# A recurrent layer's new cell computed twice: into PSUM for its tanh, and into SBUF for the next step

## The diff under test

The new cell is computed by two DVE instructions with the same inputs. The first writes to columns 256 to 319 of the step's `G` bank, which no matmul of the steps uses, and releases the tanh, which now reads it there. The second writes to the place in `TC` that the cell had before and signals a new semaphore `c2s`, for which the next step's first DVE instruction waits.

```diff
@@ names of semaphores
-... ab c2 tc ...
+... ab c2 c2s tc ...
@@ scalar: cell(c, t)
                 c.wait(act, s["c2"], S, t + 1)
-                act.activation(tc[:, :], TC[(t + 1) % 2][:, 3, :], ACT.Tanh, scale=0.5).then_inc(s["tc"], 1)
+                act.activation(tc[:, :], Gb[t % 2][:, 4 * HB:5 * HB], ACT.Tanh, scale=0.5).then_inc(s["tc"], 1)
@@ vector: step(c, t)
                 c.wait(v, s["tg"], S, t + 1)
-                c.wait(v, s["c2"], S, t)
+                c.wait(v, s["c2s"], S, t)
                 v.scalar_tensor_tensor(out=AB[:, :, :], in0=TC[t % 2][:, 0:2, :], scalar=1.0, in1=TC[t % 2][:, 2:4, :],
                                        op0=ALU.add, op1=ALU.mult).then_inc(s["ab"], 1)
                 c.wait(v, s["ab"], S, t + 1)
+                v.scalar_tensor_tensor(out=Gb[t % 2][:, 4 * HB:5 * HB], in0=AB[:, 1, :], scalar=0.5, in1=AB[:, 0, :],
+                                       op0=ALU.mult, op1=ALU.add).then_inc(s["c2"], 1)
                 v.scalar_tensor_tensor(out=TC[(t + 1) % 2][:, 3, :], in0=AB[:, 1, :], scalar=0.5, in1=AB[:, 0, :],
-                                       op0=ALU.mult, op1=ALU.add).then_inc(s["c2"], 1)
+                                       op0=ALU.mult, op1=ALU.add).then_inc(s["c2s"], 1)
                 c.wait(v, s["tc"], S, t + 1)
                 c.wait(v, s["to"], S, t + 1)
```

More of the change, by code:

```diff
@@ L2478, in lstm_phase @@
         REP_AT = 2 * S
-        names = ("w setup_v raw_in st mv rstd shift0 shift xn xt_pe xt g go tg to ab c2 tc h ht lgp lg "
+        names = ("w setup_v raw_in st mv rstd shift0 shift xn xt_pe xt g go tg to ab c2 c2s tc h ht lgp lg "
                  "gate repp gs inc part u done tot totp fin outs").split()
```

## The program it belongs to

```python
x_proj = einsum('btd,gd->btg', x, W_ih) + b_ih + b_hh
def step(carry, xp):
    h, c = carry
    i, f, g, o = split(xp + h @ W_hh.T, 4, axis=-1)
    c = sigmoid(f) * c + sigmoid(i) * tanh(g)
    h = sigmoid(o) * tanh(c)
    return (h, c), h
```

## Baseline

| what | value |
|---|---|
| median of 3 runs | 4435.55 us |
| time of the profiled execution | 4431.37 us |
| its span | 4429.5 us |
| PE busy | 3978.7 us (90%) |
| DVE busy | 3492.4 us (79%) |
| ACT busy | 2881.1 us (65%) |
| first and last start of the cell's tanh | 2946.9 and 4351.7 us |
| granted PE clock in 3000 to 4350 us | 1.00 |

### Its profile

The page is one execution under the profiler, slowest core; times in us unless marked ns, Lnnn a source line. Parts: engine busy times, 40 slices in busy tenths (PEclk is TensorE's granted clock), DMA queues, the critical chain, the costliest instruction groups (busy, mean ns, idle before and its releaser), DMA issues. The chain is left out here.

```text
span 4429.5 us, 143416 instructions
## 1 busy us (share of the span) xinstructions
PE 3978.7 (90%) x55570; PEld 2862.1 (65%) x55713; DVE 3492.4 (79%) x9562; ACT 2881.1 (65%) x7050; POOL 1199.0 (27%) x1032
## 2 busy tenths in 40 slices
PE   7999999996999999999997999978888888888882
PEld 4666666653666666666665877767777777777772
DVE  6999999995898889889886888856666666666666
ACT  6999999995888888888885767743333333333330
POOL 4777777862222222222222111000000000000000
PEclk9999999998999999999998999999999999999996
DMA  2222222211000000000002443311121111111115
GB/s 67 79 76 74 77 61 74 77 53 36 25 25 30 30 20 30 30 20 30 30 15 76 145 135 134 128 52 39 36 43 37 43 37 42 39 40 41 38 38 166
DMA packets 327038, 251.03 MB, mean 57 GB/s; under 512 B 172888, under 2 KB 291032, under 8 KB 324312
## 3 DMA queue, kind: packets, MB, share of 16 engines
q1 hardware_dynamic: 324824, 233.40, 18.2%
q10 hardware_dynamic: 1536, 8.39, 0.7%
HBM read 157.27 MB, written 67.12 MB: 51 GB/s over the span
## 5 line engine op out<-in xcount | busy, mean ns | idle before, releaser
L2578 PE MATMUL lstm_G_psum<-next_Whh,lstm_HT 128*32 128x192 f32 x8192 | 439.8, 333 | 238.6 <-DVE lstm_HT L2710 238.6
L2649 ACT ACTIVATE lstm_TC<-lstm_G_psum 128x192 f32<-128x192 f32 x512 | 169.6, 331 | 656.6 <-PE lstm_G_psum L2578 656.6
L1565 ACT ACTIVATE ssm_EX<-ssm_Z_psum,ssm_tok 128x256 f32<-128x256 f32 (+1 forms) x1024 | 371.7, 423 | 156.1 <-PE ssm_Z_psum L1396 86.3
L2570 PE MATMUL lstm_G_psum<-next_Wih,lstm_XT 128*32 128x192 f32 x8192 | 428.1, 327 | 0.0
L2578 PEld LDWEIGHTS lstm_G_psum<-next_Whh,lstm_HT 128*32 128x32 f32 x8192 | 214.4, 109 | 321.1 <-DVE lstm_HT L2710 287.9
L2697 DVE SCALAR_TENSOR_TENSOR lstm_AB<-lstm_TC 128x128 f32<-128x128 f32 x512 | 149.9, 293 | 310.0 <-ACT lstm_TC L2649 307.8
L616 ACT ACTIVATE g_PR<-g_S,g_nmax 128x512 f32<-128x512 f32 x512 | 368.7, 723 | 4.8 <-DVE g_nmax L751 4.8
L758 DVE COPY g_PT<-g_PT_psum 128x512 f32<-128x512 f32 x512 | 344.3, 683 | 25.4 <-PE g_PT_psum L485 20.6
L607 ACT ACTIVATE g_relu<-g_Z_psum,g_src 128x512 f32<-128x512 f32 x512 | 346.5, 684 | 19.3 <-PE g_Z_psum L478 19.3
L2872 POOL TENSOR_SCALAR lstm_rstd<-lstm_mv 128x4 f32<-128x4 f32 x32 | 7.2, 226 | 1277.8 <-DVE lstm_mv L2691 1277.8
L751 DVE CUSTOM_DVE_ANT_0 g_S<-g_Z_psum,g_relu 128x512 f32<-128x512 f32 x512 | 345.1, 683 | 8.8 <-ACT g_relu L607 7.3
(11 more groups left out here) (307 smaller groups left out, 10873.8 us busy)
## 6 DMA issues: line engine op xcount, KB each, us to landing
g_ADJ<-in_adj SPq DMA_DIRECT2D x64, 1024.0 KB, 7.4
x<-g_XO SPq DMA_DIRECT2D x64, 512.0 KB, 5.3
g_X<-in_x SPq DMA_DIRECT2D x32, 512.0 KB, 4.3
ssm_X<-x SPq DMA_DIRECT2D x32, 512.0 KB, 3.8
x<-ssm_OUT SPq DMA_DIRECT2D x32, 512.0 KB, 2.8
g_X<-x SPq DMA_DIRECT2D x32, 512.0 KB, 4.3
lstm_U<-x SPq DMA_DIRECT2D x128, 128.0 KB, 3.5
lstm_V<-lstm_U SPq DMA_DIRECT2D x128, 128.0 KB, 3.2
```

Source lines behind the costliest of these rows:

```text
L1565: ins = act.activation(EX[h % NE][:, col:col + n], Zb[c][:, i * CHUNK:i * CHUNK + n], ACT.Exp, bias=tok[b.slot][:, i, c, h:h + 1])
L2570: pe.matmul(bank[32 * j:32 * (j + 1), 0:n], XT[c.slot][:, kc, :, t], Wih[:, kc, j, first:last], start=False, stop=False, skip_group_check= ...
L2578: ins = pe.matmul(bank[32 * j:32 * (j + 1), 0:last - first], HT[t % 2][:, 32 * kc:32 * (kc + 1)], Whh[:, kc, j, first:last], start=False, ...
L2649: act.activation(TC[t % 2][:, 0:3, :].rearrange("p g e -> p (g e)"), Gb[t % 2][:, 0:IFG], ACT.Tanh).then_inc(s["tg"], 1)
```

## Timing with the edit

The kernel needs nearly the same time, 0.23% less.

| | before | after |
|---|---|---|
| median | 4434.75 us (16 runs) | 4424.06 us (16 runs) |
| range of the runs | 4428.7 to 4440.34 | 4421.2 to 4428.65 |
| ratio to before, 95% interval | | 0.9977 [0.9969, 0.9984] |
| time of the profiled execution, its span | 4431.37, 4429.5 us | 4422.55, 4420.8 us |
| DVE busy | 3492.4 us | 3558.2 us |

What follows compares the result with a forecast made beforehand. The chain of gates, cell, tanh and hidden state through ACT and DVE was taken to bound the stage. Saving 37 - 17 = 20 ns in 512 steps gives 10 us, from 4435.6 to 4425 us, range 4413 to 4439.

Steps and rivals of the forecast that it cites:

- The bound: The chain through ACT and DVE, not PE, sets each of 512 steps; each nanosecond saved per step is worth 0.51 us.
- The read of PSUM: The tanh of the cell reads PSUM instead of SBUF, 219 ns instead of 256: 37 ns a step saved.
- The write to PSUM: DVE writes the cell that releases the tanh to PSUM: 17 ns a step lost, bounded by 0 and 33 ns.
- The second cell: DVE's second computation of the cell, 0.23 us, barely fits its 0.32 us wait for the tanh, shortened by 37 ns.
- The sum: 37 - 17 = 20 ns a step, times 512 is 10 us, from 4435.6 us to 4425 us.

## Looking back

### Why the prediction came out

The main cause of the 10.7 us is the tanh's source: the tanh of the new cell, a link of the chain that sets each step, takes 223 ns with its input in PSUM and 256 ns with it in SBUF. With only this read moved to PSUM the kernel took 4415.95 us against 4432.94 us of the kernel before, a ratio of 0.9964 [0.9950, 0.9977]; there the cell is not written to where the tanh reads, so the tanh sees zeros, while its duration (224 ns) and the other links stay those of the changed kernel. With the cell computed twice and all of it in SBUF the kernel took 4432.24 us, 0.9997 [0.9988, 1.0006], no change. Of the 33 ns, 7 go to the write of the cell to PSUM; 21 to 30 ns are left in 14 of the 16 steps of a chunk.

Point by point:

- The bound. It was said that the chain of ACT and DVE sets each of the 512 steps and that each nanosecond saved is worth 0.51 us. **This step failed in two of 16 steps.** Where PE turns the next chunk's inputs (0.66 us of transposes), it has no idle time and sets the pace: 2716 and 2739 ns a step before, 2723 and 2740 after. The gain of the chain appears there as earlier data that wait for PE. A nanosecond is worth 0.45 us (14 steps x 32 chunks), not 0.51. The profile before had it to be read. This row of its waits (engine, line, releaser: us in total, times, longest us) says that PE waited for the transposed hidden state 448 times, which is 14 x 32, and not 512:

```profile
PE lstm_G_psum L2578 <- DVE lstm_HT L2710: 238.6, 448, 4.4
```

- The read of PSUM. 37 ns were expected, from the output gate's tanh with 219 ns. It was 33. That gate's tanh follows another instruction at once, and the cell's tanh follows a wait; whether that makes the 4 ns was not tried.
- The write to PSUM. The estimate was 17 ns, the middle between nothing and the 33 ns that a copy out of PSUM took more than one in SBUF. **This term was mis-sized**: it is 7 ns in the instruction's duration, and 6 to 8 in the distance to the tanh. A kernel that wrote the cell to PSUM while the tanh read one of the cell's two terms in SBUF took 4436.05 us, one with everything in SBUF 4432.24 us. A read's price did not carry over to a write: the bound of 33 ns held, and its middle was more than twice the price.
- The second cell. It was said that its 0.23 us fit "barely" into DVE's wait for the tanh, 0.32 us before the change and shortened to 0.28 by the faster tanh. It is hidden, but with 0.16 us to spare, since two DVE instructions that do not depend on each other overlap here: the second starts 0.14 us after the first, which takes 0.23. With the order exchanged, an ordinary step grew by 135 ns, from 2665 to 2800, and the kernel took 4471.18 us in its one run. So the order, and not the idle time alone, makes the second cell free.
- The sum. 20 ns in 512 steps gave 10 us; it is about 25 ns (33 less 7 to 8) in 448 steps, 11 us. The chain, the signs of both terms and the hidden second cell were right. That the time of 4425 us was met at 4424.06 us so closely is luck: a write that is 10 ns too dear stands against a read that is 4 ns too good and 64 steps that do not count.

The Trainium skill, Perfetto Trace Analysis, section Optimizing Scalar/DVE Operations, gives the data-access overhead of an instruction by engine and memory: about 93 ns for ScalarE on SBUF and 51 on PSUM, about 60 ns for DVE on SBUF and 125 on PSUM. It calls these the engine's busy times and puts the profiled latency at about twice them, so sizes compare only roughly. For the read by ScalarE the trace agrees in sign, with 33 ns where the two figures differ by 42. If the figures for DVE are charged to an instruction that only writes to PSUM, as an estimate from that page, each step would grow by 23 ns (65 less 42) and the change would lose; the 7 ns measured here decide against that use of them.

### What to carry to other kernels

On a chain of small dependent instructions, the memory that a link's operand lies in is a term of its own: price it for each engine and for reads and writes apart, from rows of the same form (here 33 ns less for ACT's read, 7 ns more for DVE's write). A second copy of a result was free here where it was issued behind the one that releases the next link and fitted into the wait for it; issued ahead of it, it cost nearly the distance of two issues, 135 of 143 ns, in each ordinary step. Before a saving is multiplied by the number of steps, count in how many of them the engine at the end of the chain, here PE, really waited (448 of 512).

### What the runs showed of the hardware that was not expected

- A DVE instruction of 128x64 on two SBUF operands took 225 to 226 ns into SBUF and 232 to 233 ns into PSUM. As the second of two independent ones it took 218 to 219 ns into SBUF and 226 ns into PSUM; the two starts are 143 ns apart in either order.
- POOL's multiplication of 128x4, 233 ns alone, took 758 ns (median of 32) when a DVE instruction of 128x512 on SBUF, 650 ns, started 0.01 us behind it, and 233 ns when it started 0.12 us behind. Over the six traces together, in the 148 cases where DVE started 1 to 52 ns behind, POOL took 743 to 794 ns and ended 90 to 94 ns after DVE; in the 32 cases where DVE started 117 ns or more behind, POOL took 232 to 235 ns. The Trainium skill, SBUF — State Buffer, section Who interferes with whom, calls the port pair that VectorE and GpSimd share an exclusive lock; the POOL instruction that ends just behind the DVE instruction beside it (3410.25 and 3410.15 us) agrees with that, though it is POOL whose recorded start is the earlier one. No run here moved the DVE instruction alone, so the cause of the 525 ns is inferred from these timelines and not isolated.
